# The second half of each edge list, loaded as 96 rows and 7 rows instead of as 103 rows

**Profile.** How to read it: one execution, slowest core, us unless ns; L and a number is a source line. 1 busy time by engine, 2 the same in 40 slices (tenths; PEclk the granted TensorE clock), 3 DMA queues, 4 the chain that set the end, 5 groups by cost and what they waited for, 6 DMA issues and landing times.

```text
span 1469.2 us, 36573 instructions
## 1 busy us (share of the span) xinstructions
PE 1267.0 (86%) x12470; PEld 1097.6 (75%) x12470; DVE 920.2 (63%) x3249; ACT 580.7 (40%) x1265; POOL 1022.6 (70%) x1039
## 2 busy tenths in 40 slices
PE   2357999998998988899589999999999498999996
PEld 2145888787887877788479999999999266776674
DVE  3987576777766776686526556646555535565564
ACT  2947555656656566566113413313310011121121
POOL 7667777776765766576577677777677477777773
PEclk9965999999999999999689999999999588899897
DMA  3246667667666665566768878878867624355432
GB/s 99 80 124 166 182 195 208 189 187 206 199 187 193 181 182 176 147 198 198 229 187 246 261 194 249 251 204 250 250 187 209 152 68 113 84 129 116 117 98 61
DMA packets 260338, 255.28 MB, mean 174 GB/s; under 512 B 136211, under 2 KB 217800, under 8 KB 259253
## 3 DMA queue, kind: packets, MB, share of 16 engines
q1 hardware_dynamic: 217269, 165.00, 38.6%
q0 software_dynamic: 42880, 87.88, 23.1%
HBM read 182.45 MB, written 70.31 MB: 172 GB/s over the span
## 4 chain that ended last, share of the span: by engine, by line
PE 53%; POOL 16%; issue 9%; ACT 6%; DVE 6%; DMA 4%; ACTq 3%; SPq 1%; DVEq 0%; POOLq 0%
PE ps_product L2122 25%; POOL ring_parts L1064 16%; PE ps_pack L2096 9%; PE ps_banks L2078 8%; ACT adjacency L1214 4%; PE ps_banks L2060 3%; ACTq L1244 2%; ACT packed_T L1250 2%; DMA src_raw<-in_src_dram 1%; PE ps_banks L2056 1%; DMA ring_parts<-node_table,packed_src 1%; PE ps_pack L2104 1%; DMA edge_in<-in_edge_attr_dram 1%; PE ps_banks L2166 1%; PE ps_node L2132 1%
## 5 line engine op out<-in xcount | busy, mean ns | idle before, releaser
L2122 PE MATMUL ps_product<-adjacency,table_parts 128*128 128x232 bf16 x4704 | 549.3, 267 | 4.0 <-ACT adjacency L1214 3.2
L1064 POOL DMA_INDIRECT ring_parts<-node_table_parts,src_idx x384 | 385.9, 1005 | 175.5 <-issue 119.8
L1064 POOL DMA_INDIRECT ring_parts<-node_table,src_idx x384 | 378.5, 986 | 153.0 <-issue 112.8
L2122 PEld LDWEIGHTS ps_product<-adjacency,table_parts 128*128 128x128 bf16 x4704 | 461.5, 100 | 20.6 <-issue 8.0
L1214 ACT CAST adjacency<-ps_banks 128x550 f32 x504 | 336.8, 668 | 175.7 <-PE ps_banks L2078 120.5
L2078 PE MATMUL ps_banks<-code_onehot,lo_onehot 128*128 128x400 bf16 (+2 forms) x1494 | 235.3, 269 | 50.6 <-ACT adjacency L1214 46.5
L1064 POOL DMA_INDIRECT ring_parts<-node_table,packed_src x216 | 206.1, 954 | 82.3 <-issue 65.1
L1604 DVE TENSOR_SCALAR code_onehot<-code_iota,code_T 128x600 bf16<-128x600 bf16 x504 | 184.4, 387 | 120.1 <-PE ps_banks L2078 118.7
L1250 ACT COPY packed_T<-ps_pack 67x96 f32 x416 | 97.9, 235 | 366.0 <-PE ps_pack L2096 312.2
L2078 PEld LDWEIGHTS ps_banks<-code_onehot,lo_onehot 128*128 128x128 bf16 x1494 | 148.0, 116 | 101.5 <-issue 49.3
L2096 PE MATMUL ps_pack<-pack_onehot,edge_in 128*67 128x96 f32 x1664 | 173.3, 254 | 14.5 <-ACT packed_T L1250 6.2
(11 more groups left out here) (282 smaller groups left out, 1350.7 us busy)
## 6 DMA issues: line engine op xcount, KB each, us to landing
kept_tiles<-adjacency SPq DMA_DIRECT2D x98, 406.0 KB
adjacency<-kept_tiles SPq DMA_DIRECT2D x98, 406.0 KB, 3.9
edge_in<-in_edge_attr_dram SPq DMA_DIRECT2D x207, 128.0 KB
packed_attr<-packed_T SPq DMA_DIRECT2D x8, 864.0 KB, 7.3
adjacency<-packed_attr SPq DMA_DIRECT2D x6, 1152.0 KB, 9.5
ring_parts<-node_table,src_idx POOLq DMA_INDIRECT x384
ring_parts<-node_table_parts,src_idx POOLq DMA_INDIRECT x384
node_table_parts<-table_parts SPq DMA_DIRECT2D x7, 672.0 KB, 3.7
```

Source lines behind the costliest of these rows:

```text
L1064: gps.indirect_dma_start(to, None, rows, bass.IndirectOffsetOnAxis(index, 0)).then_inc(gathered[s], 16)
L2122: product = mm(ps_product[:, 0:COLS], table_parts[:, k, part, :], adjacency[:, buffer_of(c, tile), k, :], start=(k == 0 and part == 0), st ...
```

**Timings so far.**

| | us |
|---|---|
| median of three runs | 1468.94 |
| profiled execution | 1471.0 |
| its span, first to last instruction | 1469.2 |
| TensorE busy | 1267.0 (86%) |
| VectorE busy | 920.2 (63%) |
| ScalarE busy | 580.7 (40%) |
| GpSimd busy | 1022.6 (70%) |
| mean granted TensorE clock | 0.916 of full speed |

**Reference program.**

```python
h = relu(layernorm(x))
x = x + gcn(gcn(h, W1, b1), W2, b2)          # sums over edges, scaled by 1/sqrt(degree) at both ends
h = relu(layernorm(x))
C = 0.5 * (cos(edge_weight * pi / 5) + 1) * (edge_weight < 5)
W = (silu(edge_attr_64 @ mlp_w1 + mlp_b1) @ mlp_w2 + mlp_b2) * C[:, None]
agg = segment_sum((h @ lin1_w)[src] * W, dst) / max(count, 1)
out = x + silu(agg @ lin2_w + lin2_b) @ lin_w + lin_b
```

**Change tried.** Each of the three second-half loads of 103 rows becomes two loads: 96 rows (the largest multiple of 16 that is not above 103) and the 7 rows that are left. They write the same places of the same tile. Each list's semaphore thus ends at 64 instead of 48, and the three waits ask for 64. The tail load and all other work stay as they are. SP issues 945 rows of instructions instead of 942; the rows of the other engines are the same but for the counts that they wait for.

```diff
     HALF = NG // 2
+    WHOLE_ROWS = (HALF - 1) // 16 * 16
...
                 sp.wait_ge(padded, pads)
-                sp.dma_start(to[0:HALF - 1, 1, :], rows(of, HALF, HALF - 1)).then_inc(loaded, 16)
+                sp.dma_start(to[0:WHOLE_ROWS, 1, :], rows(of, HALF, WHOLE_ROWS)).then_inc(loaded, 16)
+                sp.dma_start(to[WHOLE_ROWS:HALF - 1, 1, :], rows(of, HALF + WHOLE_ROWS, HALF - 1 - WHOLE_ROWS)
+                             ).then_inc(loaded, 16)
                 sp.dma_start(to[HALF - 1:HALF, 1, 0:TAIL], row(of[E - TAIL:E])).then_inc(loaded, 16)
...
-            dve.wait_ge(dst_loaded, 48)
+            dve.wait_ge(dst_loaded, 64)
...
-            dve.wait_ge(src_loaded, 48)
+            dve.wait_ge(src_loaded, 64)
...
-            pe.wait_ge(weight_loaded, 48)
+            pe.wait_ge(weight_loaded, 64)
```

**Forecast.** The prediction took the head's chain to be bound by the late `src` load, a 17.27 us wait. 17.5 us gained, less 3.1 for overlap and 1.0 ahead of it, gave 13.4 us: 1468.94 to 1455.5 us, range 1451 to 1461.

**Effect.** Change in run time: -1.2%.

The changed kernel took 1446.92 us (median of 6 runs, 1444.54 to 1454.56) beside 1467.05 us for the kernel before (6 runs, 1462.37 to 1471.69): a ratio of 0.9884, 95% interval 0.9861 to 0.9908. It is faster, as forecast, but by 20 us between the medians and 17.0 by the ratio (13.5 to 20.4) where 13.4 were forecast, and 1446.92 lies outside the range of 1451 to 1461. The profiled execution took 1446.59 us, its span is 1444.8 us, and its mean granted clock 0.926 where the profile of before has 0.916.

What follows compares the result with a forecast made beforehand.

Steps and rivals of the forecast that it cites:

- the 12 to 15 that were asked for: Sign in the trace: every mark after `z_nodes`, the first pass's first gather among them, stands 12 to 15 us earlier.
- The fourth rival: Loads at the start: the 96 rows still go through one engine, so 1469 within 2 us; chance 0.04.
- The small term ahead of `z_nodes`: Cast of `src` and running sum on VectorE now meet a working GpSimd: 1.0 us lost.
- The price of the overlap: VectorE's `z_nodes` beside GpSimd's tests: 4.5 us more overlap at 0.69 per us, 3.1 us lost.
- the sum of the prediction: Gain over the head: 17.5 - 3.1 - 1.0 = 13.4 us; a gain of 11 to 15.5 had chance 0.63.
- GpSimd's first stretch: GpSimd's tests ahead of the running sum: 27.6 us long, moved to start at 9.8 and end at 37.4.
- The second: Rival, head: GpSimd becomes the bound, `z_nodes` waits for its tests; gain 8.5 us, time 1460.4; chance 0.16.
- The first: Rival, head: nothing is lost to the shared ports; gain 17.5 us, time 1451.4; chance 0.14.
- The step that failed: From head to whole kernel: the 13.4 us come off the median of 1468.94, giving 1455.5 us.
- the head's cases: Range for the time, from the first rival's 1451 to the second's 1461 us.
- The third rival: Passes: a stall lets another 44 us run at TensorE's lower clock, costing 20 us, time 1475; chance 0.03.

Runs made afterwards that it cites:

- e5_97_rows: The changed kernel with each second half parted as 97 and 6 rows instead of 96 and 7: 1466.64 us, ratio 1.0013 to the kernel before.
- e7_src_whole: The changed kernel with only `dst` and `edge_weight` parted and `src` loaded as 103 rows: 1453.91 us, ratio 0.9932 to the kernel before.
- e1_again: The changed kernel timed again without an edit: 1452.12 us, ratio 0.9918 to the kernel before.
- e4_no_late_tests: The changed kernel without GpSimd's tests after the running sum, apart from one subtraction: 1444.81 us, ratio 0.9861 to the kernel before.
- e8: The changed kernel with VectorE working out 14 blocks of `z_nodes` instead of 21, ScalarE 35 instead of 28: 1448.48 us, ratio 0.9888 to the kernel before.
- e9_changed: The changed kernel once more, without an edit, on the same chip as e10: 1450.30 us, ratio 0.9897 to the kernel before.
- e10: The same edit to the changed kernel as e8, on the chip of e9_changed: 1447.38 us, ratio 0.9874 to the kernel before.

**Why the prediction was right in the head and wrong in its number.**

**What held.** The loads: no issue ahead of `nodes` takes over 0.45 us, `dst` is cast at 4.87 (5.1 in the working), `edge_weight` is turned from 7.48 (7.7), `src` is cast at 13.27 (13.7), and what ends the wait is L1984, as named. The cast gains 17.9 us where 17.5 were summed. The wait of GpSimd for the running sum is gone. The first gather is 14.5 us earlier, within the 12 to 15 that were asked for. The fourth rival, that the parting does nothing, is refuted for 96 rows, and e5_97_rows shows the case in which it would have been true.

**What was off in the head, and cancelled.** The small term ahead of `z_nodes` was taken as 1.0 us and measured 0.3: 17.9 at the cast, 17.6 at the start of `z_nodes` (60.38 to 42.78). The price of the overlap was taken as 3.1 and measured 4.1. That 17.9 - 0.3 - 4.1 comes to the sum of the prediction within 0.1 us is luck. The rate was nearly right (0.69 taken, 0.64 measured), but the overlap lasted 15.6 us and not 12.9, because GpSimd ended at 58.40 and not at 55.8. It began 0.6 later (10.37 for 9.8): L999, one of its constants, takes 0.83 us beside VectorE's cast of `dst`, where it took 0.29. And the working moved GpSimd's first stretch as a block of 27.6 us; it became 29.4 (10.37 to 39.77). Most of that comes from the running sum. One test of 208 numbers shows it, first in the kernel before, then in the changed kernel, then undisturbed in e7_src_whole:

```profile
31.39 5.22 POOL L1022 TENSOR_SCALAR test_flags<-test_row 1x208 f32<-1x208 f32 x1
30.82 2.18 POOL L1025 TENSOR_SCALAR test_flags<-test_row 1x208 f32<-1x208 f32 x1
31.36 0.72 POOL L1028 TENSOR_SCALAR test_flags<-test_row 1x208 f32<-1x208 f32 x1
```

In the changed kernel it stands beside the running sum of VectorE (30.18 to 32.48) and takes 1.46 us more than undisturbed. In the kernel before it stood beside the twelve instructions behind the cast of `src` (L1454, 31.82 to 35.53) and lost 4.50; in the changed kernel the same twelve hold L1038 instead, which takes 6.79 us and loses 4.47, so that hold was in the block already. The prediction's premise that the cast met an idle or waiting GpSimd before is therefore wrong (these lines are not among); it holds for the running sum alone.

**Which rival came.** None. The second, GpSimd as the bound, needed `z_nodes` to get nothing done beside the tests; it got 0.36 us of its work done in each us of the overlap. The first gives 1451.4, near what the changed kernel takes over all its runs, but by a mechanism that didn't occur: the overlap cost 4.1 us more than before.

**The step that failed** is the last, from the sum to the time and its range: the sum was put against the median of three runs, and the range was made of the head's cases alone. The scatter from execution to execution was put at nothing in it; "about 0.2%", 2.9 us, stands beside the range without being added. The three runs lay between 1468.87 and 1471.69 and looked as if the kernel repeated within 3 us. Over 57 runs (those of the first result, of e1_again to e4, of e5 to e8 and of e9 with e10) the kernel before has a mean of 1465.4 us and runs from 1458.8 to 1475.9; over 18 runs (the first result, e1_again, e9_changed) the changed kernel has a mean of 1450.5. The change is worth 14.8 us, give or take 1.7, and the forecast gain of 13.4 lies inside. The miss of 8.6 us is then made up of 3.6 by which the three runs lay above the mean of before, 3.6 by which the median of the six runs of the first result lay below the mean of the changed kernel (1450.5 to 1446.9), and 1.4 between 13.4 and 14.8, which the runs can't tell from nothing. Whether the first three runs lay high by chance alone the record doesn't show; the next three, of the same result, lay at 1462.37 to 1465.22. The mean of 1450.5 lies 0.5 us below the range, too, since the time that the gain was taken from was too high. A term for scatter was missing: by an estimate from the standard deviation of 3.2 us that the 57 runs show, medians of three and of six runs lie some 2.6 us apart by chance, and twice that on either side of the range would have reached 1446.

**The third rival and the clock.** It looked in the right place: the passes differ with TensorE's granted clock, if not by it alone (the profile of e1_again has 0.914 with passes of 1365.7 us, that of e4_no_late_tests 0.924 with 1367.0). But it made of it one event in one direction. The rows show many small ones. The 13.4 us between the two traces at the first sum have grown to 23.8 at the last sum of the second pass (1165.9 and 1142.1), in steps of up to some 2 us. Windows over one such step, the same four sums of the second pass, in the trace of before (stretch, length, busy us of TensorE with its count of matmuls, then of its weight loads, VectorE, ScalarE and GpSimd, PEclk, DMA share, GB/s):

```profile
826.00:830.00 4.00, 4.00 (x44) 3.91 (x43) 2.12 (x9) 1.73 (x5) 3.08 (x4) 1.00 0.75 203
830.00:834.00 4.00, 4.00 (x55) 3.56 (x54) 2.25 (x10) 0.60 (x1) 1.71 (x3) 0.90 0.95 254
834.00:838.00 4.00, 4.00 (x30) 3.31 (x28) 1.45 (x8) 0.48 (x2) 3.04 (x4) 0.67 1.01 356
...
821.80:848.00 26.20, 26.20 (x296) 24.51 (x295) 13.16 (x53) 8.74 (x20) 16.73 (x18) 0.93 0.86 248
```

and in that of the changed kernel, where these sums come 21.6 us earlier:

```profile
812.20:816.20 4.00, 4.00 (x51) 3.89 (x49) 1.82 (x11) 1.14 (x2) 3.08 (x4) 1.00 1.03 362
...
800.20:824.70 24.50, 24.50 (x295) 23.57 (x294) 13.20 (x54) 8.69 (x21) 17.63 (x19) 1.00 0.91 270
```

The same work takes 26.2 us in one and 24.5 in the other. From 834 to 838 us the clock is 0.67 on the mean, so the engine spent about two thirds of these 4 us at 1.2 GHz, and 30 matmuls got through, where the stretch of the changed kernel that answers to it has 51 at 2.4 GHz. Over the whole span a mean clock of 0.916 means 247 us at 1.2 GHz ((1 - 0.916) times 2 of 1469.2), and 0.926 means 214. Half of the 33 us between them, times TensorE's busy share of 0.87, is 14 us, an estimate: enough for the 11 that the passes of this pair differ by. The changed kernel has had 0.926, 0.914 and 0.920 in its three profiles, and over all runs with a clock on record its mean is 0.921 (18 runs) where the kernel before has 0.922 (51 runs), so this is not the change's doing. TensorE was busy without a gap ahead of this fall (8.20 of 8.20 us from 821.8 to 830), and as busy in the changed kernel (24.50 of 24.50), where none came; why the clock falls in one execution and not in another was not settled.

**What to carry to other kernels.**

A load with a prime row count (103 and 97 here) went through one DMA engine. That shows in the issue behind it on the same queue and in a DMA share of 0.07, about one sixteenth, not in its own issue, and it was cured by parting off the rows beyond a multiple of 16. The runs set these two counts against 104 and 96; that the divisors of a count decide, and not something else in it, they don't show. Where several such loads queue, the wait that stands longest in the chain is their sum: curing only the one that is named gave 2.6 us of 17.9. A gain at the start is passed on whole through a chain that nothing else bounds, less what the engines, now run side by side, cost each other. And before a sum is set against a median, one should know how far single executions of the kernel lie apart.

**What the runs showed of the hardware that was not expected.**

GpSimd, too, can be held, and for longer than a whole instruction of VectorE. Twelve 16-bit instructions of VectorE in a row (L1457, 3.71 us for all) hold one GpSimd instruction until the row is over, whichever it is: L1038 takes 6.79 us in the changed kernel, where the same one takes 2.32 in e7_src_whole, in which it is over before the twelve begin; there the hold falls two instructions further on. GpSimd's timeline in e7_src_whole:

```profile
11.86 2.32 POOL L1041 TENSOR_SCALAR first_row<-fields 1x833 f32<-1x833 f32 x1
14.26 1.56 POOL L1045 TENSOR_TENSOR test_row<-first_row 1x831 f32<-1x831 f32 x1
15.91 6.71 POOL L1046 TENSOR_SCALAR test_row<-test_row 1x831 f32<-1x831 f32 x1
```

All twelve traces show it, that of the kernel before among them, and one instruction loses 4.1 to 4.6 us each time. That is more than the 3.71 us of the twelve; the cast of `src` ahead of them (0.69) and `active` behind them (0.59) run without a gap to them, and the rows don't part the three.

By the Trainium skill (SBUF — State Buffer, Who interferes with whom) where the two engines contend, the one that issues first holds the shared ports for a whole instruction and the other waits. The rows agree in that one stands while the other runs at its own speed: the twelve take 3.69 to 3.71 us in every trace. But between twelve such instructions GpSimd did not get its turn, and to have begun first was no safeguard. L1038 begins at 11.81 in e9_changed and takes its 2.32 us, and it is the cast of `src`, from 13.29, that waits (1.38 us); in the changed kernel it begins at 12.01, 1.26 us ahead of the cast, and it is L1038 that is held while the cast takes 0.69. In `z_nodes`, with instructions of 0.34 us each, the loss is on VectorE's side: 0.64 us per us of overlap in the changed kernel and in e7_src_whole, 0.69 in the kernel before. Why VectorE loses there and GpSimd beside the twelve, the rows don't show.

The second surprise is the scatter itself: single executions of one kernel lie up to 17 us apart (1458.8 to 1475.9), with a standard deviation of 3.2 us over 57 runs, and go with the granted clock.
